# A decoder layer with attention and a state-space scan: the odd states' products of du and B move to VectorE

## Chip, cores and metric

One core of a Trainium2 chip runs the whole program. The metric is the device time of one execution in microseconds; lower is better.

## What is computed

The input x is 4 x 512 x 512 in f32, the context 4 x 512 x 256. One layer, three parts, each added to x:

```
x += attention(layernorm(x))            # 16 heads of 32, causal, a distance bias per head
x += selective_scan(context, layernorm(x))
x += ffn(layernorm(x))                  # gate, up: 512 -> 1408; down: 1408 -> 512; integer weights
```

The scan part takes the context through a projection, a convolution of four taps and silu to u (512 channels), and from u a step dt, and B and C of 16 states. For each channel and state n, along the 512 positions:

```
state[n] = state[n] * exp(dt * A[n]) + (dt * u) * B[n]
y += state[n] * C[n]
```

and the result is (y + D u) * silu(z), with z the normed x.

## The kernel before

The program has two blocks: `mixers` (attention and scan of all four batches) and `feed_forward`. In `mixers` a batch is a pass, and the passes overlap: while attention of batch b runs on TensorE, ScalarE and VectorE, its 16 states are scanned and the context side of batch b+1 is made. What each engine does in which order is written out by hand as lists of steps: `OPENING`, `CYCLE` (used for batches 0 to 2; a plus marks a step of the next batch) and `CLOSING`. Each engine goes through its own list in order and waits on semaphores. SP has a list too: it issues all DMAs.

A state n of batch b, numbered G = 16 b + n, goes through these steps:

- SP's `load_b` (L520) brings its row of B, spread over the 128 partitions, into one of three slots of `Bbc`; the load waits for the product three states before.
- GpSimd's `product` (L1227, instruction at L1237) makes du * B for all four chunks of channels, 128x2048, into one of two slots of `S`. It waits for the row and until TensorE has turned all of the state two before.
- ScalarE's `decay` (L1137) makes exp(dt * A) in two halves.
- VectorE's `scan` (L910) runs in two halves of 128x1024, in place in `S`. The first half waits for the product.
- TensorE's `turn_state` (L759) turns the state into two PSUM banks, and VectorE's `add_state` (L923) multiplies each of four row blocks with C and adds it to `yT`; a block's turn waits for the addition two blocks before.

Attention goes over 32 pairs a batch (eight for each group of four heads): `score` (L717 to L719) into two alternating pairs of banks, VectorE's `max` (L901), ScalarE's `exps` (L1115), TensorE's `turn` (L728), ScalarE's `turned` (L1125), TensorE's `weigh` (L743). Scores of pair p wait for `turned` of pair p-2. VectorE also does the convolution, the steps `near`, `mask`, `sum` and `du` of the next batch's dt, and the statistics of the norms; GpSimd does `less` and `more` of dt, the low parts of q and k, and in the closing pass the shift of the integer weights.

`feed_forward` runs four passes over 11 chunks of the hidden width. At its entry VectorE makes a flag from sums of squares of the weights, TensorE turns the rows into columns through two banks (L1384), ScalarE and VectorE split the columns in a high and a low part (L1560, L1486) and the weights as well (L1563, L1490), and TensorE reads the flag and branches. With the flag at zero the low part of the weights is left out of the products (L1398). At the end of a pass VectorE scales four row blocks (L1516), adds them to the rows (L1518), and SP stores them.

## Time and profile before

| what | us |
|---|---|
| median of three runs (1233.99 to 1238.29) | 1237.17 |
| the profiled execution | 1237.7 |
| its span, first to last instruction | 1235.4 |
| busy in the span: TensorE | 1049.4 |
| VectorE | 961.6 |
| ScalarE | 627.9 |
| GpSimd | 471.6 |

In the rows PE is TensorE (PEld its weight loads), DVE VectorE, ACT ScalarE, POOL GpSimd and SP SyncE, which issues DMAs; L910 is line 910 of the kernel. A row of a timeline gives start, duration, engine, line, operation, tile written and tiles read; the brackets tell how long the engine was idle before and what ended it. An operation that is held by another engine's access shows as a longer operation, not as idle time. The mean granted clock of TensorE is 0.921 of its full 2.4 GHz.

### The profile page before, as it was taken

The page shows a single profiled execution, that of the slowest core. Times are in us where ns is not written, and L with a number is a line of the kernel's source. Part 1 is how long each engine was busy: PE and PEld are TensorE (multiplying, and loading weights), DVE is VectorE, ACT ScalarE, POOL GpSimd, SP SyncE. Part 2 cuts the span into 40 slices and gives each one's busy share as a digit, 9 for nine tenths or more (in the row PEclk, how much of TensorE's full clock was granted, in tenths as well). Part 3 has the DMA queues.
Part 4 walks back from the last instruction along what each step waited for, and adds up shares of the span by engine and source line. Part 5 has one row for each costly group of instructions (what it writes and reads, how often), then busy time and mean ns, then how long its engine had stood idle before and what let it go on. Part 6 is the DMA issues. An engine that isn't in the chain of part 4 may idle for free. (4 is left out here: it accounts for less than half of the span.)

```text
span 1235.4 us, 16086 instructions
## 1 busy us (share of the span) xinstructions
PE 1049.4 (85%) x5753; PEld 710.5 (58%) x5753; DVE 961.6 (78%) x1147; ACT 627.9 (51%) x1295; POOL 471.6 (38%) x159
## 2 busy tenths in 40 slices
PE   5389888789998958999897699987874799999997
PEld 1146565545666644556565455665633677878785
DVE  4487798889879899787989988786788786566645
ACT  2546578444667864356777524788626431111110
POOL 0563445553445474454437534555582000000000
PEclk9599999689999977999987899998897899999999
DMA  6024221102442202153320215257301102020100
GB/s 218 26 55 128 59 70 45 59 10 77 145 126 62 56 2 67 47 175 95 78 71 1 68 34 154 62 137 213 155 26 39 74 1 103 1 95 7 36 33 34
DMA packets 39183, 90.96 MB, mean 74 GB/s; under 512 B 7050, under 2 KB 7326, under 8 KB 36291
## 3 DMA queue, kind: packets, MB, share of 16 engines
q1 hardware_dynamic: 39106, 89.97, 24.3%
q8 instruction: 45, 0.74, 0.3%
q14 instruction: 32, 0.25, 0.1%
HBM read 56.26 MB, written 8.59 MB: 52 GB/s over the span
## 5 line engine op out<-in xcount | busy, mean ns | idle before, releaser
L1237 POOL TENSOR_TENSOR S<-du,Bbc 128x2048 f32<-128x2048 f32 x64 | 311.8, 4875 | 299.3 <-PE ps L759 218.0
L910 DVE TENSOR_TENSOR_SCAN S<-dA,S 128x1024 f32<-128x1024 f32 x128 | 324.8, 2559 | 11.7 <-POOL S L1237 10.8
L759 PE MATMUL ps<-ident,S 128*128 128x128 f32 x1024 | 154.9, 295 | 56.3 <-DVE yT L923 42.6
L923 DVE SCALAR_TENSOR_TENSOR yT<-ps,CT,yT 128x512 f32<-128x512 f32 x240 | 168.1, 740 | 39.3 <-PE ps L759 38.4
L1137 ACT ACTIVATE dA<-dt,A_c 128x511 f32<-128x511 f32 x256 | 166.9, 714 | 48.5 <-DVE S L910 37.9
L759 PEld LDWEIGHTS ps<-ident,S 128*128 128x128 f32 x1024 | 123.4, 151 | 101.9 <-DVE yT L923 49.6
L901 DVE TENSOR_REDUCE nmax<-ps 128x2 f32<-128x256 f32 (+3 forms) x128 | 101.6, 815 | 65.5 <-PE ps L719 65.3
L1115 ACT ACTIVATE probs<-ps,nmax 128x128 f32<-128x128 f32 (+3 forms) x256 | 131.7, 523 | 39.9 <-DVE nmax L901 39.3
L1398 PE MATMUL ps<-xhi,whi 128*128 128x512 f32 x352 | 140.9, 400 | 6.4 <-ACT whi L1563 6.4
L1398 PE MATMUL ps<-xlo,whi 128*128 128x512 f32 x352 | 140.5, 399 | 0.0
L1125 ACT ACTIVATE PT<-ps 128x256 f32<-128x256 f32 (+3 forms) x128 | 89.5, 705 | 86.3 <-PE ps L728 69.7
L728 PE MATMUL ps<-ident,probs 128*128 128x128 f32 x640 | 104.7, 309 | 30.7 <-ACT probs L1115 30.3
L1575 ACT ACTIVATE fa<-ps,sg_c 128x512 f32<-128x512 f32 x44 | 30.4, 690 | 197.2 <-PE ps L1398 197.2
L605 PE MATMUL ps<-wvo,xnT 128*128 128x512 f32 x256 | 123.5, 626 | 0.0
L728 PEld LDWEIGHTS ps<-ident,probs 128*128 128x128 f32 x640 | 82.5, 159 | 51.5 <-ACT probs L1115 45.6
L743 PE MATMUL ps<-PT,v 128*32 128x128 f32 x1280 | 96.9, 293 | 2.7 <-ACT PT L1125 2.7
L743 PEld LDWEIGHTS ps<-PT,v 128*32 128x32 f32 x1280 | 65.5, 116 | 34.4 <-issue 23.7
L605 PEld LDWEIGHTS ps<-wvo,xnT 128*128 128x128 f32 x256 | 48.6, 200 | 62.9 <-issue 62.3
L1494 DVE SCALAR_TENSOR_TENSOR fa<-fa,ps 128x512 f32<-128x512 f32 x44 | 30.1, 685 | 66.8 <-ACT fa L1575 66.8
L717 PE MATMUL ps<-heads 98*128 98x128 f32 (+2 forms) x192 | 72.0, 397 | 11.9 <-ACT PT L1125 11.6
L1398 PEld LDWEIGHTS ps<-xhi,whi 128*128 128x128 f32 x352 | 67.1, 191 | 23.0 <-issue 6.6
L1216 POOL TENSOR_TENSOR parts<-qk,parts 128x1024 fp32r<-128x1024 f32 x16 | 41.4, 2590 | 94.4 <-ACT parts L1051 94.4
(128 smaller groups left out, 1697.8 us busy)
## 6 DMA issues: line engine op xcount, KB each, us to landing
heads<-parts SPq DMA_DIRECT2D x192, 128.0 KB
Bbc<-b_rows SPq DMA_DIRECT2D x64, 256.0 KB, 3.8
weights<-in_ffn_w SPq DMA_DIRECT2D x11, 768.0 KB, 5.3
rows<-in_x SPq DMA_DIRECT2D x4, 1024.0 KB, 5.6
wvo<-in_WvT SPq DMA_DIRECT2D x4, 1024.0 KB, 4.9
residual<-in_x SPq DMA_DIRECT2D x4, 1024.0 KB, 7.2
wvo<-in_WoT SPq DMA_DIRECT2D x4, 1024.0 KB, 8.3
x_dram<-residual SPq DMA_DIRECT2D x4, 1024.0 KB, 4.1
```

What stands on the lines that cost most here:

```text
L605: mm = pe.matmul(ring.bank(job)[0:rows, :], lhsT, rhs, start=(i == 0), stop=(i == count - 1))
L728: mm = pe.transpose(cut(ps[:, 2 * (p % 2) + a, :], jk), cut(probs[:, p % 2, a, :], jk), ident[:])
L743: mm = pe.matmul(pv[r, i * P:(i + 1) * P], v[:, jk, g * P + HD * hh:g * P + HD * hh + HD], cut(PT[:, p % 2, a, :], jk), start=(jk == 0), s ...
L759: mm = pe.transpose(cut(ps[:, 6 + t % 2, :], c), cut(S[:, G % SRING, c, :], t), ident[:])
L901: dve.tensor_reduce(nmax[:, p % 2, :], ps[:, 2 * (p % 2):2 * (p % 2) + 2, 0:cols], AX.X, ALU.max, negate=True).then_inc(maxed.sem, 1)
L910: dve.tensor_tensor_scan(flat(S[:, G % SRING, c, :]), flat(dA[:, G % 2, c, :]), flat(S[:, G % SRING, c, :]), 0.0, ALU.mult, ALU.add).then_ ...
L923: dve.scalar_tensor_tensor(out=yT[:, t, :], in0=ps[:, 6 + t % 2, :], scalar=CT[b % 2][:, t, n:n + 1], in1=yT[:, t, :], op0=ALU.mult, op1=A ...
L1115: ins = act.activation(probs[:, p % 2, a, 0:cols], ps[:, 2 * (p % 2) + a, 0:cols], ACT.Exp, bias=nmax[:, p % 2, a:a + 1], accum_out=den[:, ...
L1125: act.activation(PT[:, p % 2, :, 0:cols], ps[:, 2 * (p % 2):2 * (p % 2) + 2, 0:cols], ACT.Copy).then_inc(pt_emptied.sem, 1)
L1137: ins = act.activation(dA[:, G % 2, c, 1:], dt[b % 2][:, c, 1:], ACT.Exp, scale=A_c[:, c, n:n + 1])
L1237: pool.tensor_tensor(S[:, G % SRING, :, :], du[b % 2][:], Bbc[:, G % BRING, :].unsqueeze(1).broadcast_to([P, KC, SEQ]), ALU.mult).then_inc ...
L1398: mm = pe.matmul(o, r(a), r(b), start=(first and i == 0), stop=(last and i == len(terms) - 1))
```

## The change

States 1, 3, 5 to 15 get their product from VectorE, in two halves of 128x1024 (`product_v`), each followed sooner or later by its half of the scan; GpSimd keeps the even states. Products are counted by two semaphores, and who waited for a product (scan, B-row load, the first tap two batches later) waits for the one that belongs to the state. All the orders are written anew; those of VectorE, GpSimd and SP in the repeated pass are shown.

In the feed-forward part the tail takes each row block as soon as it is filled; the first pass turns its columns through four banks without waiting, its first gate product takes the four column blocks one by one, ScalarE splits the first weights ahead of the columns, VectorE makes the scales ahead of the first low weights, and the branch's first path is the one without low weights. The flag is turned into another bank.

```
@@ -31,6 +31,8 @@
+OWN = (1, 3, 5, 7, 9, 11, 13, 15)
...
@@ -116,117 +118,119 @@
...
 CYCLE = {
...
     "DVE": """
-        max.0 max.1 scan.3.1 add_state.2.1 max.2 max.3 max.4 scan.4.0 max.5 add_state.3.0 max.6 max.7 scan.4.1 add_state.3.1 recip.0 scan.5.0 max.8
-        add_state.4.0 max.9 scan.5.1 add_state.4.1 scale.0 add_state.5.0 max.10 max.11 conv+.0.1 conv+.0.2 conv_end+.0 scan.6.0 scan.6.1 add_state.5.1
-        conv+.1.1 conv+.1.2 conv_end+.1 max.12 max.13 add_state.6.0 add_state.6.1 conv+.2.1 conv+.2.2 conv_end+.2 max.14 max.15 scan.7.0 scan.7.1
-        scan.8.0 conv+.3.1 max.16 max.17 conv+.3.2 add_state.7.0 scan.8.1 recip.1 conv_end+.3 max.18 max.19 add_state.7.1 scale.1 u+.0 u+.1 u+.2
-        add_state.8.0 u+.3 scan.9.0 max.20 max.21 add_state.8.1 scan.9.1 max.22 max.23 CT_out+.0 add_state.9.0 near+.0 recip.2 scan.10.0 scan.10.1
-        add_state.9.1 max.24 max.25 add_state.10.0 near+.1 scan.11.0 max.26 scan.11.1 max.27 add_state.10.1 scan.12.0 mask+.0 near+.2 sum+.0 max.28
-        max.29 near+.3 scan.12.1 mask+.1 add_state.11.0 max.30 scale.2 max.31 add_state.11.1 recip.3 sum+.1 mask+.2 mask+.3 du+.0 scan.13.0
-        add_state.12.0 sum+.2 sum+.3 scan.13.1 stats1+.0 add_state.12.1 stats1+.1 add_state.13.0 stats1+.2 stats1+.3 scan.14.0 var1+.0 scan.14.1
-        add_state.13.1 scale.3 du+.1 add_state.14.0 add_state.14.1 scan.15.0 scan.15.1 du+.2 du+.3 add_state.15.0 add_wo.0 add_wo.1 stats2.0 add_wo.2
-        scan+.0.0 scan+.0.1 add_state.15.1 stats2.1 add_wo.3 stats2.2 stats2.3 skip.0 var2.0 scan+.1.0 skip.1 skip.2 skip.3 scan+.1.1 add_state+.0.0
-        add_state+.0.1 add_state+.1.0 zs.0 zs.1 gate.0 zs.2 gate.1 zs.3 gate.2 gate.3 add_state+.1.1 add.0 add.1 add.2 add.3 scan+.2.0 scan+.2.1
-        scan+.3.0 add_state+.2.0""",
+        max.0 max.1 add_state.2.1 max.2 max.3 product_v.3.1 scan.3.1 max.4 max.5 scan.4.0 add_state.3.0 scan.4.1 max.6 max.7 add_state.3.1
+        product_v.5.0 scan.5.0 product_v.5.1 scan.5.1 max.8 recip.0 add_state.4.0 add_state.4.1 max.9 add_state.5.0 scale.0 max.10 scan.6.0 conv+.0.1
+        conv+.0.2 add_state.5.1 max.11 max.12 conv_end+.0 product_v.7.0 product_v.7.1 scan.6.1 scan.7.0 max.13 conv+.1.1 conv+.1.2 max.14 conv_end+.1
+        add_state.6.0 scan.7.1 max.15 conv+.2.1 add_state.6.1 conv+.2.2 conv_end+.2 recip.1 add_state.7.0 scan.8.0 conv+.3.1 max.16 max.17 conv+.3.2
+        u+.0 conv_end+.3 scan.8.1 max.18 max.19 scale.1 add_state.7.1 u+.1 product_v.9.0 product_v.9.1 max.20 u+.2 max.21 u+.3 scan.9.0 scan.9.1
+        add_state.8.0 add_state.8.1 max.22 max.23 CT_out+.0 add_state.9.0 recip.2 scan.10.0 product_v.11.0 scan.10.1 max.24 near+.0 product_v.11.1
+        scan.11.0 scan.11.1 max.25 near+.1 near+.2 near+.3 add_state.9.1 add_state.10.0 add_state.10.1 mask+.0 max.26 max.27 mask+.1 add_state.11.0
+        add_state.11.1 max.28 scale.2 max.29 mask+.2 mask+.3 scan.12.0 scan.12.1 max.30 max.31 product_v.13.0 scan.13.0 product_v.13.1 add_state.12.0
+        scan.13.1 add_state.12.1 recip.3 stats1+.0 stats1+.1 stats1+.2 stats1+.3 add_state.13.0 sum+.0 sum+.1 var1+.0 du+.0 scale.3 add_state.13.1
+        scan.14.0 scan.14.1 add_wo.0 product_v.15.0 product_v.15.1 scan.15.0 sum+.2 sum+.3 add_state.14.0 du+.1 du+.2 scan.15.1 add_state.14.1
+        add_state.15.0 add_wo.1 du+.3 add_wo.2 add_wo.3 add_state.15.1 stats2.0 stats2.1 stats2.2 stats2.3 scan+.0.0 scan+.0.1 var2.0 skip.0
+        add_state+.0.0 product_v+.1.0 product_v+.1.1 skip.1 scan+.1.0 scan+.1.1 add_state+.0.1 add_state+.1.0 add_state+.1.1 skip.2 skip.3 zs.0 zs.1
+        gate.0 gate.1 zs.2 zs.3 product_v+.3.0 gate.2 gate.3 scan+.2.0 scan+.2.1 scan+.3.0 add.0 add.1 add.2 add.3 add_state+.2.0""",
...
     "POOL": """
-        product.4 split_lo.1 product.5 split_lo.2 product.6 product.7 product.8 split_lo.3 product.9 product.10 product.11 product.12 less+.0 less+.1
-        more+.0 more+.1 less+.2 less+.3 more+.2 more+.3 product.13 product.14 rstd1+.0 product.15 product+.0 product+.1 rstd2.0 split_lo+.0 product+.2
-        product+.3""",
+        split_lo.1 product.4 split_lo.2 product.6 product.8 split_lo.3 product.10 less+.0 less+.1 less+.2 less+.3 more+.0 more+.1 product.12
+        product.14 more+.2 rstd1+.0 more+.3 product+.0 rstd2.0 split_lo+.0 product+.2""",
     "SP": """
-        load_wo.0 stack0.1 load_ctx+.0 load_b.6 load_b.7 load_b.8 stack1.1 load_b.9 stack0.2 stack1.2 load_b.10 load_b.11 stack0.3 store_b+.0 stack1.3
-        load_b.12 load_b.13 load_x+.0 load_b.14 load_b.15 load_b+.0 load_b+.1 load_wv+.0 stack1+.0 load_b+.2 load_b+.3 store_x2.0 stack0+.0 load_b+.4
-        load_b+.5 load_res+.0""",
+        stack0.1 load_wo.0 stack1.1 load_b.6 load_b.7 load_ctx+.0 load_b.8 stack0.2 load_b.9 load_b.10 stack1.2 store_b+.0 stack0.3 load_b.11 stack1.3
+        load_b.12 load_b.13 load_b.14 load_b.15 load_x+.0 load_b+.0 load_b+.1 load_b+.2 load_wv+.0 load_b+.3 load_b+.4 stack0+.0 stack1+.0 store_x2.0
+        load_res+.0 load_b+.5""",
...
@@ -441,7 +445,16 @@
-    dA_done, dBu_done, scan_done = sem("dA_done"), sem("dBu_done"), sem("scan_done")
+    dA_done, scan_done = sem("dA_done"), sem("scan_done")
+    dBu_pool, dBu_own = Steps(sem("dBu_pool"), "product"), Steps(sem("dBu_own"), "product_v")
+
+    def wait_product(eng, b, n, hf=1):
+
+        if n in OWN:
+            dBu_own.wait(eng, "product_v", b, (n, hf))
+        else:
+            dBu_pool.wait(eng, "product", b, n)
...
@@ -523,7 +536,7 @@
                 sp.wait_ge(b_stored.sem, b_stored.at(b, 16))
             if G >= BRING:
-                sp.wait_ge(dBu_done, G - BRING + 1)
...
@@ -903,12 +916,24 @@
 
         def scan(G, hf):
 
-            if hf == 0:
-                dve.wait_ge(dBu_done, G + 1)
+            if hf == 0 or G % STATE in OWN:
+                wait_product(dve, *divmod(G, STATE), hf)
             dve.wait_ge(dA_done, 2 * G + hf + 1)
             c = slice(2 * hf, 2 * hf + 2)
             dve.tensor_tensor_scan(flat(S[:, G % SRING, c, :]), flat(dA[:, G % 2, c, :]), flat(S[:, G % SRING, c, :]), 0.0,
                                    ALU.mult, ALU.add).then_inc(scan_done, 1)
+
+        def own_product(b, n, hf):
+            G = STATE * b + n
+            if hf == 0:
+                if n == min(OWN):
+                    dt_done.wait(dve, "du", b, KC - 1)
+                dve.wait_ge(b_loaded[G % BRING], 16 * (G // BRING + 1))
+                if G >= SRING:
+                    dve.wait_ge(st_filled, TT * (G - SRING + 1))
+            c = slice(2 * hf, 2 * hf + 2)
+            dve.tensor_tensor(S[:, G % SRING, c, :], du[b % 2][:, c, :], Bbc[:, G % BRING, :].unsqueeze(1).broadcast_to([P, 2, SEQ]),
+                              ALU.mult).then_inc(dBu_own.sem, 1)
 
...
-                act.wait_ge(dBu_done, STATE * (b - 1))
+                wait_product(act, b - 2, max(n for n in range(STATE) if n not in OWN))
+                wait_product(act, b - 2, max(OWN))
...
-            if n == 0:
+            if n == min(i for i in range(STATE) if i not in OWN):
...
-                               ALU.mult).then_inc(dBu_done, 1)
+                               ALU.mult).then_inc(dBu_pool.sem, 1)
 
...
-    down_done = sig("down_done", MC)
+
+    down_done, out_filled = sig("down_done", MC - 1), sig("out_filled", TT)
...
+
+    def turned_bank(f, k):
+
+        return ps[:, (4, 6, 7, 5)[k] if isinstance(f, int) and f == 0 else 6 + k % 2, :]
...
-                if k >= 2:
+                if k >= 2 and not (isinstance(f, int) and f == 0):
                     pe.wait_ge(xlo_done.sem, xlo_done.at(f, k - 1))
                 for t in range(TT):
-                    mm = pe.transpose(cut(ps[:, 6 + k % 2, :], t), cut(xl[:, t, :], k), ident[:])
...
+                if m == MC - 1:
+                    mm.then_inc(out_filled.sem, 1)
+            if m < MC - 1:
+                mm.then_inc(down_done.sem, 1)
 
...
+            first = isinstance(f, int) and f == 0
+            if not first:
+                pe.wait_ge(xlo_done.sem, xlo_done.at(f, KC))
             for m in range(MC):
...
-                products(gate_bank(m), [(cut(whi[:, m, 0, :], k), cut(wlo[:, m, 0, :], k)) for k in range(KC)], cols,
-                         (wlow, True), True, True).then_inc(gate_filled.sem, 1)
+                if first and m == 0:
+
+                    for k in range(KC):
+                        pe.wait_ge(xlo_done.sem, xlo_done.at(f, k + 1))
+                        mm = products(gate_bank(m), [(cut(whi[:, m, 0, :], k), cut(wlo[:, m, 0, :], k))], cols[k:k + 1],
+                                      (wlow, True), k == 0, k == KC - 1)
+                    mm.then_inc(gate_filled.sem, 1)
+                else:
+                    products(gate_bank(m), [(cut(whi[:, m, 0, :], k), cut(wlo[:, m, 0, :], k)) for k in range(KC)], cols,
+                             (wlow, True), True, True).then_inc(gate_filled.sem, 1)
...
         columns_of(0)
         pe.wait_ge(flag_done, 2)
         any_low = pe.value_load(flag[0:1, 0:1], min_val=0, max_val=1)
 
-        with pe.If(any_low > 0):
+        with pe.If(any_low < 1):
+            sequences(False)
+        with pe.Else():
             sequences(True)
-        with pe.Else():
-            sequences(False)
...
-            else:
-                down_done.before(dve, f, MC - 1 + m)
+            elif m == 0:
+                out_filled.before(dve, f, TT)
...
         def tail(f):
-            dve.wait_ge(down_done.sem, down_done.at(f, MC))
             dve.wait_ge(xr_loaded.sem, xr_loaded.at(f, 16))
             for t in range(TT):
+                dve.wait_ge(out_filled.sem, out_filled.at(f, t + 1))
...
         most_squares()
         set_flag()
         split_columns(0)
+        scales()
         split_weights(0)
-        scales()
...
+        split_weights(0)
         split_columns(0)
-        split_weights(0)
         split_weights(1)
```

## Rows read from the trace of the kernel before

**Rows 1.** The page's first part: busy us, share of the span, instructions.

```profile
PE 1049.4 (85%) x5753; PEld 710.5 (58%) x5753; DVE 961.6 (78%) x1147; ACT 627.9 (51%) x1295; POOL 471.6 (38%) x159
```
**Rows 2.** Busy us of each engine by stretch of the span.

```profile
core 0: us, PE busy (x) PEld busy (x) DVE busy (x) ACT busy (x) POOL busy (x), PEclk, DMA share, GB/s
143.00:272.00 129.00, 103.60 (x671) 70.75 (x672) 119.73 (x128) 86.42 (x184) 65.71 (x20) 0.84 0.18 49
272.00:365.00 93.00, 92.20 (x480) 55.19 (x480) 73.28 (x84) 49.38 (x103) 43.78 (x12) 1.00 0.37 106
365.00:494.00 129.00, 102.75 (x683) 69.41 (x678) 120.65 (x129) 87.63 (x187) 66.58 (x21) 0.86 0.19 52
587.00:718.00 131.00, 104.35 (x685) 70.76 (x682) 121.12 (x129) 87.86 (x187) 66.32 (x20) 0.87 0.19 51
812.00:954.00 142.00, 101.13 (x714) 72.67 (x711) 114.06 (x130) 90.85 (x225) 82.92 (x36) 0.87 0.34 106
954.00:1236.00 282.00, 259.09 (x1121) 206.53 (x1121) 176.72 (x282) 54.71 (x71) 3.02 (x3) 0.97 0.13 46
```
**Rows 3.** VectorE's waits: whole span; 365 to 494 us; 812 to 954 us. Total, times, longest.

```profile
DVE S L910 <- POOL S L1237: 10.8, 4, 4.6
...
DVE nmax L901 <- PE ps L719: 5.8, 4, 2.2
...
DVE nmax L901 <- PE ps L719: 13.9, 10, 3.7
```
**Rows 4.** Product, scan and two multiplies by line: count, ns minimum, median, maximum.

```profile
L1237 POOL TENSOR_TENSOR S<-du,Bbc x64: 4512/4554/6507, 56.9 to 918.9; 128x2048 f32<-128x2048 f32 x64
...
  DMA Bbc<-b_rows: 48.0, 6
...
L910 DVE TENSOR_TENSOR_SCAN S<-dA,S x128: 2219/2279/6596, 61.4 to 932.4; 128x1024 f32<-128x1024 f32 x128
...
L1507 DVE TENSOR_TENSOR hlo<-h,hhi x44: 691/691/696, 971.7 to 1224.6; 128x512 fp32r<-128x512 f32 x44
...
L1490 DVE TENSOR_TENSOR low<-weights,whi x11: 1749/1752/1759, 959.8 to 1013.2; 128x1536 fp32r<-128x1536 f32 x11
```
**Rows 5.** Timeline, VectorE, 427 to 492 us: start us, us, what.

```profile
431.82 5.35 DVE L910 TENSOR_TENSOR_SCAN S<-dA,S 128x1024 f32<-128x1024 f32 x1
...
458.66 1.61 DVE L889 TENSOR_TENSOR dt<-dt,scr 128x512 f32<-128x512 f32 x1
...
480.93 4.30 DVE L893 TENSOR_TENSOR du<-dt,u 128x512 f32<-128x512 f32 x1
```
**Rows 6.** Timeline, GpSimd and VectorE, 305 to 320 us.

```profile
307.60 10.02 POOL L1237 TENSOR_TENSOR S<-du,Bbc 128x2048 f32<-128x2048 f32 x2 [7.80 <-DMA Bbc<-b_rows]
...
313.52 6.25 DVE L910 TENSOR_TENSOR_SCAN S<-dA,S 128x1024 f32<-128x1024 f32 x1
```
**Rows 7.** Timeline, VectorE, 868 to 899 us.

```profile
870.91 3.99 DVE L910 TENSOR_TENSOR_SCAN S<-dA,S 128x1024 f32<-128x1024 f32 x1
...
895.84 3.63 DVE L910 TENSOR_TENSOR_SCAN S<-dA,S 128x1024 f32<-128x1024 f32 x1
```
**Rows 8.** Timeline, 956 to 965 us: where the feed-forward part begins.

```profile
956.49 1.25 PE L1384 MATMUL ps<-ident,rows 128*128 128x128 f32 x8 [0.98 <-DVE xlo L1486]
...
957.81 1.29 DVE L1486 TENSOR_TENSOR xlo<-ps,xhi 128x512 fp32r<-128x512 f32 x2 [0.78 <-ACT xhi L1560]
...
958.27 2.85 ACT L1563 ACTIVATE whi<-weights 128x1536 fp32r<-128x1536 f32 x2
...
964.15 0.77 PE L1398 MATMUL ps<-xhi,whi 128*128 128x512 f32 x1 [6.41 <-ACT whi L1563]
```
**Rows 9.** Timeline, 1222 to 1236 us: the last chunk and the tail.

```profile
1225.71 0.39 PE L1398 MATMUL ps<-whi,hlo 128*128 128x512 f32 x1
...
1227.54 0.69 DVE L1516 TENSOR_TENSOR ot<-ps,sd_b 128x512 f32<-128x512 f32 x1 [2.23 <-PE ps L1398]
```
**Rows 10.** Timeline, 1098 to 1108 us: a tail between two passes.

```profile
1098.74 0.69 DVE L1516 TENSOR_TENSOR ot<-ps,sd_b 128x512 f32<-128x512 f32 x1 [0.54 <-PE ps L1398]
```

More of the change, by code:

```diff
@@ L121 @@
+        turn_state.1.0 k.1.1 k.1.2 k.1.3 v.0.0 v.0.1 v.0.2 v.0.3 turn_state.1.1 v.1.0 v.1.1 v.1.2 v.1.3 v.2.0 v.2.1 v.2.2 v.2.3 v.3.0 v.3.1 v.3.2
         v.3.3 turn_state.2.0""",
     "DVE": """
-        conv.0.1 conv.0.2 conv.1.1 conv_end.0 stats1.0 conv.1.2 conv.2.1 conv_end.1 conv.2.2 conv.3.1 stats1.1 u.0 conv.3.2 conv_end.2 conv_end.3 u.1
-        u.2 u.3 stats1.2 stats1.3 var1.0 CT_out.0 near.0 near.1 near.2 near.3 mask.0 mask.1 sum.0 du.0 mask.2 mask.3 sum.1 sum.2 sum.3 du.1 du.2 du.3
-        scan.0.0 scan.0.1 scan.1.0 add_state.0.0 scan.1.1 add_state.0.1 add_state.1.0 scan.2.0 scan.2.1 scan.3.0 add_state.1.1 add_state.2.0""",
+        conv.0.1 conv.0.2 conv.1.1 conv_end.0 conv.1.2 conv_end.1 conv.2.1 conv.2.2 u.0 conv.3.1 conv_end.2 conv.3.2 u.1 u.2 conv_end.3 u.3 CT_out.0
@@ L126 @@
+        stats1.0 stats1.1 stats1.2 stats1.3 var1.0 near.0 near.1 mask.0 near.2 near.3 mask.1 mask.2 mask.3 sum.0 sum.1 du.0 du.1 sum.2 sum.3 du.2 du.3
+        scan.0.0 scan.0.1 add_state.0.0 product_v.1.0 product_v.1.1 add_state.0.1 scan.1.0 scan.1.1 add_state.1.0 product_v.3.0 scan.2.0 scan.2.1
+        scan.3.0 add_state.1.1 add_state.2.0""",
     "ACT": """
         tap.0 tap.1 tap.2 tap.3 tanh.0 tanh.1 tanh.2 tanh.3 xdbl_out.0 dt_out.0 dt_out.1 exp.0 dt_out.2 dt_out.3 exp.1 exp.2 exp.3 ln.0 rows1.0
-        rows1.1 rows1.2 rows1.3 decay.0.0 xnT_out.0 xnT_out.1 decay.0.1 xnT_out.2 xnT_out.3 q_out.0 decay.1.0 decay.1.1 k_out.0 decay.2.0 decay.2.1
@@ L129 @@
-        decay.3.0 q_out.1 k_out.1 split_hi.0 decay.3.1 decay.4.0 v_out.0 v_out.1 v_out.2 v_out.3""",
+        rows1.1 rows1.2 rows1.3 decay.0.0 xnT_out.0 decay.0.1 xnT_out.1 xnT_out.2 xnT_out.3 decay.1.0 decay.1.1 q_out.0 k_out.0 q_out.1 split_hi.0
+        k_out.1 decay.2.0 decay.2.1 v_out.0 decay.3.0 decay.3.1 decay.4.0 v_out.1 v_out.2 v_out.3""",
     "POOL": """
-        rstd1.0 less.0 less.1 less.2 less.3 more.0 more.1 more.2 more.3 product.0 product.1 product.2 split_lo.0 product.3""",
+        rstd1.0 less.0 less.1 less.2 less.3 more.0 more.1 more.2 more.3 product.0 split_lo.0 product.2""",
@@ new lines @@
+        score.25 weigh.23 turn_state.10.0 turn_state.10.1 turn.24 turn.25 score.26 score.27 weigh.24 weigh.25 turn.26 turn_state.11.0 turn.27
+        turn_state.11.1 score.28 score.29 turn.28 turn.29 weigh.26 weigh.27 score.30 score.31 turn_state.12.0 turn.30 turn.31 weigh.28 weigh.29
+        weigh.30 turn_state.12.1 wo.0.0 wo.0.1 wo.0.2 wo.0.3 den.3.0 turn_state.13.0 weigh.31 rec.3.0 turn_state.13.1 wo.0.4 wo.1.0 wo.1.1 wo.1.2
+        wo.1.3 wo.1.4 wo.2.0 wo.2.1 wo.2.2 turn_state.14.0 wo.2.3 wo.2.4 wo.3.0 wo.3.1 wo.3.2 turn_state.14.1 turn_state.15.0 wo.3.3 wo.3.4
@@ L214 @@
[L214 to L222 removed]
+        score.0 score.1 q.2.0 turn_state.2.1 q.2.1 q.2.2 q.2.3 k.2.0 k.2.1 turn.0 turn.1 score.2 score.3 turn_state.3.0 k.2.2 weigh.0 weigh.1 k.2.3
@@ L969, in _ @@
                 make_du(b, n)
+            if what == "product_v":
+                own_product(b, *n)
             if what == "scan":
@@ L1444, in _ @@
         pe.wait_ge(most_done, 1)
-        pe.transpose(ps[0:1, 4, 0:P], most[:], ident[:]).then_inc(flag_turned, 1)
+        pe.transpose(ps[0:1, 0, 0:P], most[:], ident[:]).then_inc(flag_turned, 1)
         columns_of(0)
```

129 lines of the change are left out of this document (62 added, 67 removed).

## Prediction, made before the changed kernel was run

> **What bounds the kernel now.** I read the busy shares first: VectorE 78%, TensorE 85%, GpSimd 38% of the whole span [rows 1]. Such averages mix stages, so next came a table of stretches. The mixer part is three passes of some 222 us that repeat, a closing one of 236 us, and a feed-forward part from 954 us on. Each repeated pass has two halves of opposite kind [rows 2]. In the first (272 to 365 us) TensorE is busy 92.2 of 93 us at full granted clock, VectorE 73.3. In the second (365 to 494 us) VectorE is busy 120.7 of 129 us, 93.5%, and TensorE 102.8 at a mean granted clock of 0.86. The same second half stands at 143 to 272 and at 587 to 718 us; the closing pass has it at 812 to 954 us, but there VectorE is busy only 114 of 142. In the feed-forward part TensorE is the loaded one (259 of 282 us).
>
> Then the waits [rows 3]: in the VectorE-bound stretch its longest group is 5.8 us, in four waits of a row maximum for scores. Scans waited for GpSimd's product 10.8 us in the whole kernel, four times. So the product's own lateness is no bound. What GpSimd does cost VectorE is collisions: a multiply of du takes 4.30 us beside a product, where an undisturbed one of its size takes 0.69; a scan half 5.35 instead of 2.28 [rows 4, 5]. Such excess is inside VectorE's busy time, not in its waits.
>
> **The change, part by part.** All sums start from the profiled execution, 1237.7 us (span 1235.4), 0.5 us over the median 1237.17 of the three runs.
>
> *The own halves.* A half is a two-operand multiply of 128x1024 from SBUF, which the trace does not show. Two neighbours of that kind are in it, 128x512 at 0.691 and 128x1536 at 1.752 us [rows 4]; on the line between them 1024 columns take 1.22 us. I use that, with no lower end (the broadcast operand could only cost), and 1.22 + 3.6 as the upper one, the excess of the du row. There are 64 halves: 78 us more VectorE work. GpSimd loses 32 products of 4.55 us, 146 us, from an engine that is 38% busy: worth nothing by itself.
>
> Where do they fall? In both plans state 5's scan stands near the ninth row maximum and state 7's near the fifteenth, so the states keep their place beside attention. States 1, 3 and 5 lie in the TensorE-bound half: 7.3 us against VectorE's 19.7 idle us there. I cost them at nothing; the cover is the projections and score matmuls on TensorE, and if it were gone they would cost their 7.3 us a pass. States 7 to 15 lie in the VectorE-bound half: ten halves, +12.2 us a stretch.
>
> *The collisions removed.* Odd products own most of what is removable. The largest of a pass, a half of state 2's scan that product 3 stretched to 6.25 us, is in the TensorE-bound half [rows 6] and pays nothing. In the VectorE-bound half product 15 held up the du multiply (4.30 - 0.69 = 3.6 us) and product 13 a sum (1.61 - 0.69 = 0.9): 4.5 us a stretch come back. The 5.35 us scan is product 12's, which GpSimd keeps. The new order still has such a place: a mask step (two SBUF operands) two additions behind the one that releases product 12. So I give nothing back for it.
>
> The Trainium skill, page "SBUF — State Buffer", section "Who interferes with whom", says that a VectorE instruction with two SBUF inputs and a GpSimd one that reads SBUF exclude each other for the whole of the instruction that came first. The trace agrees (4.30 against 0.69). By it the own halves are themselves open to being held by even products, each up to the rest of one; the sum with that is the second rival's.
>
> *The idle time.* The net is +7.7 us of work in a stretch with 8.3 idle. Bounds: all of it in idle time (-0.6 us a stretch) or none (+7.7). The idle is waits for scores, and the new order has only one own half of the stretch's five states directly ahead of a row maximum that waits (9.1 ahead of 20). One of the four waits is 1.5 us; I fill that and take +6.2. Three stretches: **+18.6 us**.
>
> *The closing pass.* Odd states 7 to 15 again add 12.2; products 11 and 13 no longer hold a scan half (3.99 and 3.63 against 2.28, so 3.1 us back) [rows 7]. Net +9.1 in a stretch with 28 idle us, 13.9 of them waits for scores [rows 3]. Bounds 0 and +9.1; I take the middle, **+4.5**, because half the idle is of the kind that extra work can fill.
>
> *Waits that move.* The own product waits for its B row and for the state two before it to be turned. Behind it in VectorE's queue stand its scan, row maxima and additions; who waits for those are ScalarE's exponentials and TensorE's turns. In the new order the addition of the state two before stands ahead nearly everywhere, so that wait is met. On SP, each B-row load waits for the product three states before; row 9 now stands behind one set of head-stacking transfers, row 11 behind another and behind the store of B, row 5 of the next pass behind the residual load, and the x load behind rows 14 and 15. GpSimd waited 48.0 us, six times, for rows [rows 4], 7.8 of them before product 2 of this pass [rows 6], with little of it passed on to scans; a late row of an odd state would now stop VectorE. Between 0 and one such wait a pass; I take 0, as most B-row loads keep two or three states of lead in the new order. ScalarE's first tap waits for two counters in place of one, both long reached: 0. In the opening VectorE's statistics move behind the u steps, and own halves replace product 1 and 3: 0, between -4 and +4.
>
> *Feed-forward.* At its entry TensorE's first product starts at 964.15, though the last low part of the columns is done at 959.1 and the first weights at 959.8 [rows 8]: the rest is TensorE's own, reading the flag and taking the branch. The change lets the turns run without waiting, makes the first weights ahead of the columns, and puts the path that is taken first. Data could then be there by about 957. If the branch still costs its time, the gain is the 1.0 us that the turns waited; if it vanishes, up to 7.2. I take **-6**, as something is left of reading the flag. At the end the tail starts when the first of four row blocks is ready: its second matmul starts at 1225.71 and takes 0.39, the tail now starts at 1227.54, so **-1.4** [rows 9]. Between passes the tail is held by the low parts of the next columns, ending at 1098.20, against 1098.74 now [rows 10]: -0.5, three times. Sum **-9.0**, between -2.4 and -10.2.
>
> **Sum:** 1237.7 + 18.6 + 4.5 - 9.0 = 1251.8, say **1252**; with none to half of a stretch's idle time filled (+23.1 or +10.6; closing +9.1 or +4.5) 1244 to 1261.
>
> **The rivals.**
>
> *1. The idle time takes it all (faster).* Place: the VectorE-bound stretch. Its 8.3 idle us swallow the 7.7 (-0.6 each, -2), the closing pass its 9.1, and the feed-forward gain remains: 1237.7 - 2 - 9 = 1227. It decides when a stretch grows by less than 1.8 us, so from 5.9 of the 8.3 us filled. For it: an own half is at hand wherever its scan is, and the whole order is new. Against it: VectorE already runs at 93.5% in an in-order queue.
>
> *2. The collisions stay.* Place: own halves, sums and mask steps beside the even products. If as much is held up as before, a stretch pays all 12.2 and the closing pass 6: 1237.7 + 36.6 + 6 - 9 = 1271. For it: every half is an operation of the kind that is held, and the mask step. Against it: in the new order products 6, 8, 10 and 14 start where VectorE runs additions and row maxima, which read PSUM and show no excess.
>
> *3. The entry of the feed-forward part does not get shorter.* The branch costs what it did; the part gains 4.0, not 9.0: 1256.8.
>
> **How the numbers follow.** A measurement can tell 0.3% here, 3.7 us. Forecast 0.44 (0.10 of it within 0.3%, where the stretch grows by 2 to 4 us), rival 1 0.30 (0.03 of it within), rival 2 0.15, rival 3 0.11. Faster 0.27, same 0.13, slower 0.34 + 0.15 + 0.11 = 0.60. The range leaves out the tail of rival 1 below 1228 and the far part of rival 2 above 1268.
>
> **What would show it.** Own halves at 1.2 us, 64 of them, some higher where an even product runs; GpSimd's products 32. VectorE's busy time in each VectorE-bound stretch up by 7 to 8 us and the stretch longer by about 6, the TensorE-bound half unchanged at 93. The du multiply back at 0.7. In the feed-forward part the first product some 4 us behind the part's start, not 10, and the last tail 1.4 us closer to the last product. Wrong if a stretch stays at 129 us (the idle time took it), if odd states' scans or halves wait for B rows, or if the TensorE-bound half gets longer.

## The result, and the profile after

The changed kernel took 1218.6 us (median of four runs, 1211.9 to 1227.9) against 1237.7 for the kernel before on the same chip: ratio 0.986, 95% interval 0.982 to 0.991. Two later groups of six runs gave medians of 1226.7 and 1227.4, ratios 0.993 [0.991, 0.995] and 0.991 [0.988, 0.994]. The medians lie 9 to 19 us below those of the kernel before; the prediction said 1252, slower by 14. The profile below is of the longest of the four runs, 1227.9 us. The profiles of the two later groups are of their longest runs too (1233.5 and 1235.0), so where the shorter runs save time is not seen.

The page's first part, busy time by engine, answers to [rows 1]:

```profile
PE 1057.1 (86%) x5753; PEld 709.9 (58%) x5753; DVE 997.3 (81%) x1211; ACT 627.2 (51%) x1295; POOL 281.5 (23%) x127
```

The costliest groups by line, kernel after: count, busy us, mean ns, idle us before it. Then the scan's row of the kernel before, from the same view:

```profile
L923 DVE TENSOR_TENSOR_SCAN S<-dA,S 128x1024 f32<-128x1024 f32 x128 | 296.6, 2343 | 8.7 <-POOL S L1265 8.3
L1265 POOL TENSOR_TENSOR S<-du,Bbc 128x2048 f32<-128x2048 f32 x32 | 151.4, 4730 | 290.5 <-PE ps L772 223.1 <-DVE du L906 67.3
...
L935 DVE TENSOR_TENSOR S<-du,Bbc 128x1024 f32<-128x1024 f32 x64 | 76.7, 1220 | 7.2 <-PE ps L772 7.1
```

```profile
L910 DVE TENSOR_TENSOR_SCAN S<-dA,S 128x1024 f32<-128x1024 f32 x128 | 324.8, 2559 | 11.7 <-POOL S L1237 10.8
```

The 64 own halves are there at 1.22 us each, 76.7 us, just as costed. Yet VectorE's busy time rose only from 961.6 to 997.3, by 35.7: the other 41 us came off its other work, 28.2 of them off the scans (324.8 to 296.6).

The stretches that answer to [rows 2], cut where the kernel after changes from one kind to the other, and its mixer and feed-forward ends:

```profile
272.00:360.00 88.00, 83.01 (x453) 51.48 (x452) 77.68 (x91) 51.59 (x108) 28.24 (x9) 1.00 0.36 109
360.00:493.00 133.00, 112.34 (x713) 73.03 (x711) 124.63 (x139) 85.48 (x182) 33.56 (x15) 0.88 0.19 53
...
812.00:952.00 140.00, 102.58 (x692) 73.06 (x690) 123.33 (x139) 87.10 (x215) 49.33 (x29) 0.83 0.34 102
952.00:1226.00 274.00, 259.36 (x1121) 207.21 (x1121) 176.41 (x282) 54.65 (x71) 3.02 (x3) 0.98 0.13 47
```

A pass is as long as before (88 + 133 = 221 us against 93 + 129 = 222), but it is divided in another way. In its second half VectorE has as much idle time as before, 133 - 124.6 = 8.4 us against 8.3. In its first half the idle time fell from 19.7 us (93 - 73.3) to 10.3 (88 - 77.7). This does not hang on where the stretches are cut. The next rows are cut at the same three steps in both kernels, the end of the last scan and the first and the ninth row maximum of a pass, before and then after:

```profile
271.00:325.40 54.40, 53.65 (x205) 28.87 (x204) 45.64 (x56) 22.41 (x37) 24.86 (x7) 0.98 0.35 100
325.40:352.00 26.60, 26.56 (x182) 17.92 (x181) 18.97 (x21) 19.89 (x49) 12.30 (x3) 1.00 0.44 134
```

```profile
271.60:320.40 48.80, 44.25 (x193) 25.80 (x192) 44.86 (x57) 25.06 (x40) 16.59 (x6) 1.00 0.25 69
320.40:348.30 27.90, 27.65 (x190) 18.82 (x188) 24.80 (x23) 19.45 (x49) 4.76 (x2) 1.00 0.68 217
```

VectorE's idle time falls from 8.8 to 3.9 us ahead of the first row maximum and from 7.6 to 3.1 us between the two. In the rest of the pass it is 11.7 us before and 12.1 after.

What moved on TensorE's side is seen in the projections alone (its line L605 before, L618 after). The rows give TensorE's busy time and that of its weight loads in the two halves of a pass, before and then after:

```profile
272.00:365.00 93.00, 58.37 (x126) 22.00 (x124) 1.00 0.37 106
365.00:494.00 129.00, 29.69 (x51) 9.06 (x52) 0.86 0.19 52
```

```profile
272.00:360.00 88.00, 48.67 (x106) 18.93 (x106) 1.00 0.36 109
360.00:493.00 133.00, 40.04 (x71) 11.94 (x70) 0.88 0.19 53
```

Twenty projection matmuls, 9.7 us, went from the stretch that TensorE filled to the one in which it had room (22 and 11.4 us when cut at the first row maximum). The waits changed owner, too. VectorE's for scores (L914 on L732) and ScalarE's for row maxima (L1143 on L914), whole span, after; then the same two before:

```profile
DVE nmax L914 <- PE ps L732: 35.1, 36, 2.9
...
ACT probs L1143 <- DVE nmax L914: 75.9, 65, 8.4
```

```profile
DVE nmax L901 <- PE ps L719: 65.3, 39, 4.3
...
ACT probs L1115 <- DVE nmax L901: 39.3, 41, 2.9
```

VectorE used to wait for attention; now attention waits for VectorE, and the length of the pass is nearly the same.

The feed-forward part's entry, its first tail and its last one (timelines, after) answer to [rows 8], [rows 10] and [rows 9]:

```profile
951.24 0.69 DVE L1027 TENSOR_TENSOR residual<-ps,residual 128x512 f32<-128x512 f32 x1 [0.16 <-PE ps L626]
...
956.43 0.77 PE L1431 MATMUL ps<-xhi,whi 128*128 128x512 f32 x1
...
1088.61 1.29 DVE L1532 TENSOR_TENSOR xlo<-ps,xhi 128x512 fp32r<-128x512 f32 x2 [0.78 <-ACT xhi L1606]
1089.82 0.68 DVE L1562 TENSOR_TENSOR ot<-ps,sd_b 128x512 f32<-128x512 f32 x1
...
1216.70 0.69 DVE L1562 TENSOR_TENSOR ot<-ps,sd_b 128x512 f32<-128x512 f32 x1 [0.89 <-PE ps L1431]
...
1217.60 0.39 PE L1431 MATMUL ps<-whi,hlo 128*128 128x512 f32 x1
```

The first product starts 4.5 us after the mixers' last addition (951.93) and before the columns' low parts are all done; the tail between passes starts right behind them; the last tail starts 1.3 us before the last product ends.

### The profile page after: what moved, and what is told of

Its sections match the earlier page's. It is cut to its first block and busy times, and to the rows that moved or that the text cites. A ratio compares the mean times of both kernels' runs of the same rounds, so it can differ in the third digit from the quotient of the medians.

```text
span 1225.5 us, 16155 instructions
## 1 busy us (share of the span) xinstructions
PE 1057.1 (86%) x5753; PEld 709.9 (58%) x5753; DVE 997.3 (81%) x1211; ACT 627.2 (51%) x1295; POOL 281.5 (23%) x127
## 5 line engine op out<-in xcount | busy, mean ns | idle before, releaser
L923 DVE TENSOR_TENSOR_SCAN S<-dA,S 128x1024 f32<-128x1024 f32 x128 | 296.6, 2343 | 8.7 <-POOL S L1265 8.3
L1265 POOL TENSOR_TENSOR S<-du,Bbc 128x2048 f32<-128x2048 f32 x32 | 151.4, 4730 | 290.5 <-PE ps L772 223.1
L1165 ACT ACTIVATE dA<-dt,A_c 128x511 f32<-128x511 f32 x256 | 167.1, 716 | 56.6 <-DVE dt L902 30.6
L772 PE MATMUL ps<-ident,S 128*128 128x128 f32 x1024 | 148.6, 289 | 33.1 <-DVE yT L948 27.0
L1143 ACT ACTIVATE probs<-ps,nmax 128x128 f32<-128x128 f32 (+3 forms) x256 | 131.9, 524 | 76.2 <-DVE nmax L914 75.9
L772 PEld LDWEIGHTS ps<-ident,S 128*128 128x128 f32 x1024 | 120.6, 148 | 74.5 <-issue 35.4
L741 PE MATMUL ps<-ident,probs 128*128 128x128 f32 x640 | 100.8, 297 | 38.4 <-ACT probs L1143 38.2
L618 PE MATMUL ps<-wvo,xnT 128*128 128x512 f32 x256 | 127.0, 640 | 4.8 <-DVE xnT L856 4.8
L914 DVE TENSOR_REDUCE nmax<-ps 128x2 f32<-128x256 f32 (+3 forms) x128 | 102.1, 817 | 35.4 <-PE ps L732 35.1
L741 PEld LDWEIGHTS ps<-ident,probs 128*128 128x128 f32 x640 | 77.7, 151 | 70.1 <-ACT probs L1143 54.1
L618 PEld LDWEIGHTS ps<-wvo,xnT 128*128 128x128 f32 x256 | 49.1, 203 | 68.5 <-issue 63.0
L935 DVE TENSOR_TENSOR S<-du,Bbc 128x1024 f32<-128x1024 f32 x64 | 76.7, 1220 | 7.2 <-PE ps L772 7.1
```

The source lines that it names most:

```text
L618: mm = pe.matmul(ring.bank(job)[0:rows, :], lhsT, rhs, start=(i == 0), stop=(i == count - 1))
L741: mm = pe.transpose(cut(ps[:, 2 * (p % 2) + a, :], jk), cut(probs[:, p % 2, a, :], jk), ident[:])
L772: mm = pe.transpose(cut(ps[:, 6 + t % 2, :], c), cut(S[:, G % SRING, c, :], t), ident[:])
L914: dve.tensor_reduce(nmax[:, p % 2, :], ps[:, 2 * (p % 2):2 * (p % 2) + 2, 0:cols], AX.X, ALU.max, negate=True).then_inc(maxed.sem, 1)
L923: dve.tensor_tensor_scan(flat(S[:, G % SRING, c, :]), flat(dA[:, G % 2, c, :]), flat(S[:, G % SRING, c, :]), 0.0, ALU.mult, ALU.add).then_ ...
L1143: ins = act.activation(probs[:, p % 2, a, 0:cols], ps[:, 2 * (p % 2) + a, 0:cols], ACT.Exp, bias=nmax[:, p % 2, a:a + 1], accum_out=den[:, ...
```

## The experiments

In the ratios below the denominator is the kernel before, measured beside each kernel on the same chip.

### The two parts of the change alone, and the whole once more

The first kernel takes the feed-forward function of after and all else of before. The second does the reverse, and the third is the changed kernel, unedited.

> Mixer part of before, feed-forward part of after. Both theories expect the feed-forward gain alone: in the profile the first product some 7.7 us earlier behind the part's start, the tail 1.4 us shorter, 10.5 us in all: 1227 us. Under 1222 the parts would not add up.

> Mixer part of after (own halves and new orders), feed-forward part of before. Theory A (the idle time of VectorE takes the halves; the mixer part stays as long): 1237 in some runs and 15 us less in those at the higher granted clock, median 1222 to 1237. Theory B (the forecast: the halves cost what they take): 1255. If the change gained only in the feed-forward part, 1237 in all runs.

> The changed kernel once more, for a spread and a second profile. Its four runs were 1211.9 to 1227.9 us with mean granted clocks of 0.932 (1212) and 0.92 (1225 to 1228); the profile shown was of the longest. If the clock of TensorE in the mixer part sets which of the two it is, a profile of about 1212 us shows the mixer part ending near 938 us, not 953, with fewer us at the lower clock (198 us in the first profile), and the feed-forward part the same 273 us. If it is something else, a profile of 1212 us shows the same us at the lower clock.

The feed-forward alone took 1231.7 us, ratio 0.9971 [0.9957, 0.9984]: 3.6 us off, where about 10 were expected. The mixers alone took 1234.0 us, ratio 0.9970 [0.9947, 0.9993]: 3.7 us off by the ratio, 1.7 by the medians, with runs from 1224.4 to 1238.1. The whole took 1226.7. So the mixers, for which the prediction had +23.1, came out no slower, and by the ratio slightly faster. The question about the clock stays undecided, as the profiled run was again the longest (1233.5 us).

### The own halves in the old orders

This kernel has the orders of before, with each own half put directly ahead of its half of the scan and the odd products struck from GpSimd's order. Its feed-forward part is that of before.

```
-        ... recip.0 scan.5.0 max.8 add_state.4.0 max.9 scan.5.1 ...
+        ... recip.0 product_v.5.0 scan.5.0 max.8 add_state.4.0 max.9 product_v.5.1 scan.5.1 ...
```

> Own halves put into the orders of before, each directly ahead of its scan half, GpSimd's odd products dropped, nothing else moved; feed-forward part of before. Theory A (idle time takes them): within 5 us of 1237. Theory B2 (the halves cost about 20 us, and it is the new orders that gave this back): 1250 to 1262. Theory C (the halves gain by themselves, collisions and waits for GpSimd being dearer than they looked): under 1232.

It took 1344.4 us, ratio 1.0854 [1.0833, 1.0875], which none of the three theories had. Its groups by line:

```profile
L921 DVE TENSOR_TENSOR_SCAN S<-dA,S 128x1024 f32<-128x1024 f32 x128 | 345.7, 2713 | 20.2 <-ACT dA L1163 10.3 <-POOL S L1263 7.8
...
L933 DVE TENSOR_TENSOR S<-du,Bbc 128x1024 f32<-128x1024 f32 x64 | 89.7, 1402 | 0.3 <-PE ps L770 0.3
```

The scans cost 345.7 us where before they cost 324.8, although half of GpSimd's products are gone, and an own half costs 1.40 instead of 1.22. The collisions did not leave with the odd products; they moved to what VectorE ran beside the even ones and beside GpSimd's other steps. The timelines of VectorE and GpSimd show one, a scan half right behind its own half:

```profile
455.20 6.54 DVE L921 TENSOR_TENSOR_SCAN S<-dA,S 128x1024 f32<-128x1024 f32 x1
...
455.08 4.51 POOL L1263 TENSOR_TENSOR S<-du,Bbc 128x2048 f32<-128x2048 f32 x1 [18.84 <-PE ps L770]
```

A pass of this kernel is 252 us long with VectorE busy 221.3 of them (309 to 561 us), so 30.7 idle us were left unused.

### The new orders without own halves

```
-OWN = (1, 3, 5, 7, 9, 11, 13, 15)
+OWN = ()
-        (VectorE)  ... u+.1 product_v.9.0 product_v.9.1 max.20 ...
+        (VectorE)  ... u+.1 max.20 ...
-        (GpSimd)   ... product.8 split_lo.3 product.10 ...
+        (GpSimd)   ... product.8 product.9 split_lo.3 product.10 product.11 ...
```

> The new orders and the new feed-forward, with all 64 products on GpSimd as before and no own halves. Theory 1, the new orders are what pays, and the own halves only cost: VectorE has 78 us less to do, so this is faster than the changed kernel, under 1210 us, ratio under 0.98. Theory 2, orders and own halves pay together, since GpSimd's products of odd states run beside VectorE's work again and come late for scans that the new orders placed for an own half: slower than the changed kernel, 1235 us or more, ratio 1.0 or more, with GpSimd busy 64 x 4.7 us or longer and VectorE waiting for products.

It took 1297.3 us, ratio 1.051 [1.048, 1.054], as theory 2 had it. VectorE has 64 multiplies less to do, and still its scans are late and long:

```profile
L1261 POOL TENSOR_TENSOR S<-du,Bbc 128x2048 f32<-128x2048 f32 x64 | 299.6, 4685 | 354.1 <-PE ps L769 300.3 <-DVE du L903 45.4 <-DMA Bbc<-b_rows 8.4
L920 DVE TENSOR_TENSOR_SCAN S<-dA,S 128x1024 f32<-128x1024 f32 x128 | 343.4, 2710 | 37.9 <-POOL S L1261 25.0 <-ACT dA L1161 12.8
```

The scans wait 25.0 us for products (8.3 in the kernel after) and take 343.4 us. Either half of the change alone loses, the new orders 64 us and the own halves 109; together they win.

### Less and more VectorE work in the new orders

In the thin kernel each own half is 64 columns wide instead of 512 in each chunk; the odd states' scans read du, so the odd products are left out of the result. In the doubled kernels each own half is made twice, first all of them, then only those of states 1, 3, 5 (early) or of 7 to 15 (late).

```
-            dve.tensor_tensor(S[:, G % SRING, c, :], du[b % 2][:, c, :], ...
+            dve.tensor_tensor(S[:, G % SRING, c, 0:64], du[b % 2][:, c, 0:64], ...
```

```
+            dve.tensor_tensor(S[:, G % SRING, c, :], ...).then_inc(made_once, 1)
+            twice[0] += 1
+            dve.wait_ge(made_once, twice[0])
             dve.tensor_tensor(S[:, G % SRING, c, :], ...).then_inc(dBu_own.sem, 1)
```

> The changed kernel with each own half cut from 512 to 64 columns (the odd states' scans take du itself as their input, so the products' numbers are left out of the result); every instruction, wait and order stays. VectorE loses about 64 x 1.0 = 64 us (an estimate: 1.22 us a half, an eighth of its columns). Theory A, VectorE's work sets the length of the stretches that it bounds (the premise of the prediction's sum): the mixer part loses at least what states 7 to 15 had, 5 states x 2 halves x 1.0 us x 3 stretches = 30 us, with the closing part's 5 to 10 us up to 40; ratio to the kernel before about 0.955 to 0.965. Theory B, in the new orders the halves lie in time in which VectorE would otherwise wait: under 10 us off, ratio 0.98 to 0.99.

> The changed kernel with each own half made twice, the second behind the first: 64 x 1.22 = 78 us more of VectorE, and about 64 x 0.06 us for the wait between them. Theory A (VectorE's work counts in full in the stretches that it bounds): +37 us for states 7 to 15 of three passes, +5 to +10 in the closing part, more where the other half turns VectorE-bound; ratio to before 1.02 to 1.05. Theory B (waiting time takes it): VectorE has some 20 to 30 us of idle time left in each pass, so under +15 us; ratio under 1.0.

> The changed kernel with only the own halves of states 1, 3 and 5 made twice: 24 x 1.22 = 29 us more of VectorE, plus 24 waits of about 0.06 us. The prediction's step, these states lie in a stretch that TensorE bounds and cost nothing: within 5 us of the changed kernel (1210 to 1232 us). The other theory, VectorE's queue is in order and what it does late in that stretch is late for TensorE too, since the new orders left no room: +25 us or more.

> The changed kernel with only the own halves of states 7 to 15 made twice: 40 x 1.22 = 49 us more of VectorE, plus 40 waits of about 0.06 us. The prediction's step, 12.2 us in each VectorE-bound stretch counts in full: 12.2 x 3 = 37 us and 5 to 12 in the closing part, +40 to +50 us over the changed kernel. The other theory, only what is beyond the idle time counts: some 10 us of each pass are taken up, +10 to +20 us. If early and late both cost their full length, all four passes are at the point where VectorE decides from one end to the other.

| kernel | us | ratio to before | own halves, us | VectorE busy, us |
|---|---|---|---|---|
| thin | 1210.5 | 0.9795 [0.976, 0.983] | 16.9 | 937.6 |
| changed kernel | 1218.6 to 1227.4 | 0.986 to 0.993 | 76.7 | 997.3 |
| early twice | 1261.6 | 1.0195 [1.017, 1.022] | 106.5 | 1045.5 |
| late twice | 1292.6 | 1.0455 [1.043, 1.048] | 133.3 | 1054.3 |
| all twice | 1324.3 | 1.072 [1.068, 1.076] | 163.0 | 1102.6 |

Downwards 59.8 us of own halves are worth 8 to 17 us, nearer to theory B's 10 than to theory A's 30; upwards 86.3 us cost 97 to 106 (theory A, and more). The changed kernel stands at a bend: taking VectorE's work away gives little, and adding to it counts in full. The late halves show this most plainly: 56.6 us more of them cost 65 us, above both numbers expected, while the scans did not get longer (290.5 us). One pass of thin and one of all twice, busy time by engine:

```profile
281.00:498.00 217.00, 194.18 (x1156) 124.35 (x1154) 186.36 (x227) 136.49 (x288) 59.13 (x24) 0.93 0.26 76
```

```profile
300.00:545.00 245.00, 199.52 (x1156) 126.93 (x1156) 228.47 (x243) 136.37 (x288) 61.79 (x24) 0.91 0.23 67
```

Thin leaves VectorE 30.6 idle us in a pass, and the pass is still 217 us long, where the changed kernel's is 220. TensorE is busy 194 of them in both (194.6 after). What holds the thin pass at 217 is not shown. Doubled, VectorE is busy 228.5 of 245 us and TensorE 199.5.

The prediction costed the early halves at nothing, since they lie where TensorE bounds. Against the changed kernel beside it (1227.4) their doubling cost 34.2 us for 29.8 us of halves, so in the new orders VectorE's work there is not free. The scans got longer as well (312.3 against 296.6 us); how much of the cost is theirs is not separated.

### Thin halves in the old orders; thin products on GpSimd

The first edit is the thin one above in the old-order kernel. The second and third cut GpSimd's products to 64 columns in each chunk, in the kernel before (all 64) and in the changed one (its 32); the scans of their states read du, so these products are left out of the result:

```
-            pool.tensor_tensor(S[:, G % SRING, :, :], du[b % 2][:], ...
+            pool.tensor_tensor(S[:, G % SRING, :, 0:64], du[b % 2][:, :, 0:64], ...
```

> The own halves in the old orders (the kernel that took 1344 us), each cut from 512 to 64 columns as before (the odd states' scans take du itself as their input, so the odd products' numbers are left out of the result); feed-forward of before. Theory A, the own halves cost VectorE their length and the old orders add their own disorder: the 64 us come off, 1270 to 1285 us, still slower than the kernel before. Theory B, the old orders have no time left for VectorE work but lose nothing by the odd products leaving GpSimd: about half of what the thin products of the kernel before gave (27 us), so 1218 to 1230 us; then one and the same half costs about 1.8 us each in the old orders and 0.15 to 0.25 in the new ones.

> The kernel before with each product on GpSimd cut from 512 to 64 columns (the scans take du itself as their input, so the products' numbers are left out of the result); orders and waits stay. Nearly no GpSimd work is left beside the scans. Theory 1, in the old orders the lengthening of VectorE's work beside GpSimd's products (some 60 us over the run, by my sum over the trace) and the waits for products are on the path: 30 us or more off, ratio 0.975 or less. Theory 2, that lengthening falls where VectorE would have waited for something else: under 10 us off, ratio above 0.992.

> The changed kernel with its 32 remaining products on GpSimd cut from 512 to 64 columns (the even states' scans take du itself as their input, so the even products' numbers are left out of the result). Theory 1, GpSimd's products still hold VectorE up where it counts: 15 us or more off the changed kernel, 1212 us or less. Theory 2, in the new orders TensorE is what ends last, so less work beside VectorE gives as little as the thin own halves gave: 5 to 12 us off the neighbour's 1227, 1215 to 1222 us.

With thin halves the old orders took 1239.7 us, ratio 1.0027 [1.0013, 1.0041]. This is neither theory's number (1218 to 1230, 1270 to 1285), but it gives the price: full halves cost 1344.4 - 1239.7 = 105 us there, for 60.6 us more of halves (89.7 against the 29.1 of the thin ones) and 48 us more of scans:

```profile
L921 DVE TENSOR_TENSOR_SCAN S<-dA,S 128x1024 f32<-128x1024 f32 x64 | 151.0, 2377 | 13.4 <-ACT dA L1163 6.9 <-POOL S L1263 6.5
L921 DVE TENSOR_TENSOR_SCAN S<-dA,du 128x1024 f32<-128x1024 f32 x64 | 146.7, 2292 | 2.2
```

The scans sum to 297.7 us (151.0 + 146.7) against 345.7. The same halves cost 8 to 17 us in the new orders. So the cost is a property of the orders, not of the operation.

With thin products the kernel before took 1206.7 us, ratio 0.9786 [0.975, 0.982], 26 us off, between the two expectations. So all 64 products together held the path of the kernel before for about that much; the prediction gave back 16.6 for the odd half of them (4.5 in three stretches and 3.1). With thin products the changed kernel took 1211.5 us, ratio 0.9803 [0.978, 0.983], 7 to 16 us under it. That lies just inside theory 1's bound of 1212, and the spread of the changed kernel's own medians does not tell the two theories apart.

### The third constant of the feed-forward

Ten profiles, most of them of the variants above, hold the new feed-forward part as it is. In seven, the first profile among them, the part took 270.0 to 270.2 us from the mixers' last addition to its own. In three, those of the feed-forward alone and of both repeats of the changed kernel, it took 273.4 to 274.0. The repeat's timeline shows a wait that the seven do not have:

```profile
957.17 0.45 SPq L1395 DMA_DIRECT2D sd_b<-in_s_down  x1
957.83 0.33 SPq L1373 DMA_DIRECT2D rows<-x_dram  x1
...
962.52 0.17 DVE L1506 TENSOR_SCALAR sg_c<-sg_c 128x11 f32<-128x11 f32 x1 [2.52 <-DMA sd_b<-in_s_down]
...
962.93 1.49 ACT L1609 ACTIVATE whi<-weights 128x1536 fp32r<-128x1536 f32 x1 [2.61 <-DVE sgu_c L1508]
```

The next rows' load comes 0.7 us behind sd_b's, sd_b lands 5.3 us after its issue, and the scales, which wait for all three constants, hold VectorE for 2.5 and ScalarE for 2.6 us. In the first profile TensorE entered the part at half the full clock (0.50 granted from 953 to 956 us; the columns' low parts followed each other every 0.86 us instead of 0.60), the rows' load came 2.4 us behind, sd_b landed in 3.5, and nobody waited. All ten go this way: the turns of the columns took 1.9 us in the three and 3.2 to 3.6 in the seven, and sd_b landed after 5.3 to 5.5 us and after 3.4 to 3.6. The edit:

```
-            sp.dma_start(dst[:], src).then_inc(consts_in, 16)
+            sp.dma_start(dst[:], src).then_inc(down_in if dst is sd_b else consts_in, 16)
```

> The changed kernel with the load of sd_b, the last of the feed-forward's three constants, counted on a semaphore of its own and waited for at the first residual addition instead of ahead of the scales; the load itself stays where it is. Theory F1, in the repeat and in the kernel with the new feed-forward alone the shorter entry is partly given back because the scales wait for sd_b behind the next rows on SP's queue (fa's first operation at 967.45 us against 963.34 in the first profile of the changed kernel): the feed-forward after the mixers' end falls from 273.4 to about 270 us, the time by 2 to 4 us against the unedited changed kernel of this call. Theory F2, ScalarE's weights or something else are late as well: under 1 us, feed-forward still 273 us.

> The changed kernel once more, unedited, as the neighbour on the same chip for the kernel whose scales don't wait for sd_b. Both theories: between 1212 and 1228 us; its profile has the feed-forward at 273.4 us after the mixers' end if the late constant is the rule, at 270.2 if it was an exception.

> The kernel whose scales don't wait for sd_b, once more, since its first profile entered the feed-forward at the lower granted clock, where sd_b was in time in other profiles too. If this profile enters it at the full clock: theory F1 (sd_b is what was late) 270 us from the mixers' end to the last residual addition, theory F2 273.4 as in the three profiles of the changed feed-forward that entered at the full clock. The time: 1212 to 1228 us by both.

The edited kernel took 1223.4 us [0.985, 0.991] beside the unedited one's 1227.4 [0.988, 0.994], then 1227.7 [0.988, 0.995]: no difference that can be told. In its profiles the part took 270.1 and 269.8 us, but both began the turns at the lower clock, where sd_b was in time without the edit too. That the wait is gone is certain from the edit; that it is worth 3 us is not shown by it.

## Why the prediction was wrong

**The own half's price** was right: 1.22 us, 64 times. So were GpSimd's 32 products and the wait steps costed at nothing: the own halves waited 7.1 us in two waits in all, none of them for a B row (0.7 us in one of the repeats), and scans 8.3 us for products.

**The step that failed is that the TensorE-bound half stays at 93 us and takes its own halves for nothing, while those of states 7 to 15 add 12.2 us to the VectorE-bound one.** I took the division of a pass as given and read the room in the second half alone, 8.3 us. The new orders moved the division: 9.7 us of projections went to the second half, which became 4 us longer (6.2 in the sum); the first became 5 us shorter (0 in the sum), and VectorE's idle time fell there, from 19.7 to 10.3 us, while that of the second half stayed at 8.4. The unit for the sum was the pass: 28 idle us, 19.5 us of halves. That the moved projections are the cause of the fuller first half is argued from the traces, not shown: the engines' orders wait for one another in a ring, and I did not exchange one alone.

**The collisions** were the term sized too small. I gave back 4.5 us a stretch, and nothing in the first half because TensorE bounded it. In a pass VectorE's busy time rose from 193.9 (73.28 + 120.65) to 202.3 us (77.68 + 124.63), 8.4 for 19.5 us of halves, so 11 us a pass came back: 8.2 in the second half, where the sum had 4.5, and 2.9 in the first, where it had none. By line, from one pass's first scan to the next, the scans fell from 80.2 to 72.6 us and the du multiplies from 6.3 to 2.6. By the page "SBUF — State Buffer" of the Trainium skill, section "Who interferes with whom", own halves are open to even products. In the old orders they were (1.40 us, scans at 2713 ns); in the new ones the mean half is 1.22 us and the mean scan 2343 ns, so there the new orders kept the two mostly apart. Of the held operations of [rows 5] not only the du multiply and the sum came back but the 5.35 us scan too, for which I had given nothing. The mask steps pay instead, as the prediction feared, but less: the four of a pass took 6.5 us where before they took 4.7, one of them 4.0. VectorE's du multiply, the scan that follows it and its mask step by line (minimum, median, maximum ns), after:

```profile
473.92 0.69 DVE L906 TENSOR_TENSOR du<-dt,u 128x512 f32<-128x512 f32 x1
476.44 4.88 DVE L923 TENSOR_TENSOR_SCAN S<-dA,S 128x1024 f32<-128x1024 f32 x2
```

```profile
L896 DVE SCALAR_TENSOR_TENSOR scr<-rows,scr x12: 684/837/4006, 219.0 to 672.7; 128x512 f32<-128x512 f32 x12
```

No scan half of that stretch takes over 2.6 us (here two in 4.88). So a pass adds up, with 1 us to spare: 19.5 us of halves, 11 back from collisions, 9.4 out of idle time. That is where the halves went; it does not say why the new orders could use the idle time.

**The closing pass**, +4.5 in the sum: from its first scan to the mixers' end it took 226.9 us against 227.9. **The three repeated passes**, +18.6 in the sum, took 663.0 us against 664.0 (first scan of the first to first scan of the closing one). In the two repeats, whose runs were longer, the mixers ended at 954.7 and 955.2 us, against 951.9 here and 953.3 before.

**The feed-forward**, -9.0 in the sum: its length fell by 9.4 us in the first pair of profiles (279.6 to 270.2), the entry from 10.8 to 4.5 us (-6.3 against -6), the tails by 0.6 and 1.3 (0.5 and 1.4). As the median of many runs it gave 3.6 us. Two things were in the way. The entry in the profile of before was not the usual one: in the four other profiles of the old part the gap at the branch is 3.4 to 3.8 us and the part takes 277.4 to 278.3. In the kernel with the old feed-forward and new mixers (mixers' end 952.71) the entry is

```profile
955.90 1.97 PE L1412 MATMUL ps<-ident,rows 128*128 128x128 f32 x8 [0.98 <-DVE xlo L1514]
...
961.33 0.77 PE L1426 MATMUL ps<-xhi,whi 128*128 128x512 f32 x1 [3.46 <-ACT whi L1591]
```

with a gap of 3.5 us at the branch instead of the 6.4 of [rows 8], and a part of 277.4 us. And in the profile of the feed-forward alone the part has sd_b's wait and takes 273.4 us, where seven others take 270. 277.4 - 273.4 = 4.0 is about what was measured.

**Rival 1** had the number of the repeats (1227) and the sign, but not the place: it let the second half's 8.3 idle us swallow the halves. They are still there, so that its number fits is in part luck. **Rival 2** describes the old-order kernel, with a larger bill than it had. **Rival 3** fell: the entry did get shorter.

The prediction names two ranges, 1244 to 1261 for the sum and 1228 to 1268 behind the chances; all three medians lie below both. Its wait of 1.5 us is the mean of four waits of 0.6 to 2.2 us, and its feed-forward terms add up to 8.9 and not 9.0; neither changes the account.

## What to carry to other kernels

When the orders of all engines are made anew along with an edit, the old profile's stretches are no frame for it: add the work to the whole repeating pass, with all its idle time and all its collisions, and ask what each engine could move into the other's gap. The idle time is a bound and no forecast: the old-order kernel used none of it. Work added to a queue that runs in a fixed order has no price of its own. The same 64 halves cost 105 us in one order and 8 to 17 in another; a thin and a doubled variant show in two runs on which side of the bend a kernel stands. And read an entry that occurs once per run from more than one profile before taking its whole gap as a gain.
